# Sixteen tiles' own buffers, values kept beside the transposed tile, and a threshold found in 15 rounds

### What is the reference?

```python
x = x + xattn(layernorm(x), ctx, ctx, mask)         # 16 heads of 8
x = x + attn(layernorm(x), w_q, w_k, w_v, w_o)      # 16 heads, 4 key/value heads, rotary, 32 x 32 scores
# mixture of experts: T = 4096 tokens, E = 8 experts, F = 256
probs = softmax(xt @ Wg)                             # T x E
pT = probs.T
_, top_idx = top_k(pT, T // E)                       # each expert picks its 512 best tokens
sel = zeros((E, T), bool).at[arange(E)[:, None], top_idx].set(True)
masked = where(sel, pT, -inf)
tok2exp = where(sel.any(0), argmax(masked, 0), argmax(pT, 0))
weights = take_along_axis(probs, tok2exp[:, None], 1)[:, 0]
for e in range(E):
    gate = where(tok2exp == e, weights, 0.0)
    out = out + gate[:, None] * (gelu(xt @ W1[e]) @ W2[e])
x = x + out
```

### Which lines change?

Four things change. In self-attention the value projection writes beside the transposed tile in the same PSUM bank, from weights that are zero outside each group's columns (sw_vg), and one copy of ScalarE takes a tile's transposition and the values of the tile before it; the four copies into VB go. The threshold is found in 15 rounds of two bits, with three trial values counted in each, and TensorE's router steps stand at every third quarter of a unit; the matmuls that count the slots stand behind unit 17, not 24. The choice of expert is made for the sorted tiles first and for the dense tiles after the slots are known. The rings go: each row tile, expert weight and result has a buffer of its own, all weights are loaded in one go, and the rows in six groups.

```diff
+    digit = np.concatenate([np.arange(1, 4) * 4 ** r for r in range(14, -1, -1)])
+    digit = np.broadcast_to(digit, (P, digit.size))
...
+        sw_vg = sb("sw_vg", [P, NG, NG * HD])
...
-        xt = sb("xt", [P, 4, P])
+        XV = sb("XV", [P, 4, 2, P])
+        xt = XV[:, :, 0, :]
         KB = sb("KB", [P, 4, BT, NG, SQ])
-        VB = sb("VB", [P, 4, BT, NG, HD])
...
-        NLD = 6
-        XSL = sb("XSL", [P, NLD, ROW])
-        WST = OT[:, 0:NLD * F].rearrange("p (t f) -> p t f", t=NLD)
-        free_n = xn[:, :, :, :].rearrange("p a w c -> p (a w) c")
-        XST, YST = free_n[:, 0:3, :], free_n[:, 3:7, :]
+        XSL = sb("XSL", [P, SLOTS - SORTED, ROW])
+        GROUPS = [0, 1, 4, 8, 12, 16, SLOTS]
+
+        def row(t):
+            return PAY[:, t, :] if t < SORTED else XSL[:, t - SORTED, :]
+
+        def group_of(t):
+            return sum(t >= g for g in GROUPS[1:])
+
+        def expert_w1(t):
+            return OT[:, t * F:(t + 1) * F] if t < T // F else \
+                KB[:, :, :, :, :].rearrange("p k b g q -> p (k b g q)")[:, (t - T // F) * F:(t - T // F + 1) * F]
+
+        def row_out(t):
+            return QD[:, t // 4, t % 4, :, :].rearrange("p h q -> p (h q)") if t < 16 else \
+                SX[:, t // 4 - 4, 4 * (t % 4):4 * (t % 4) + 4, :].rearrange("p n k -> p (n k)")
+
+        XST = xn[:, 0, 0:3, :]
...
-            def load_rows(t):
-                if t >= NLD:
-                    sp.wait_ge(st_row[t % 4], 16 * ((t - NLD) // 4 + 1))
-                sp.dma_start(XSL[:, t % NLD, :], rows_in[t * P:(t + 1) * P, :]).then_inc(ld_row[t % NLD], 16)
-
-            def load_weights(t):
-                if t >= NLD:
-                    sp.wait_ge(s_h, t - NLD + 1)
-                sp.dma_start(WST[:, t % NLD, :], W1[bass.ds(own[t], 1), :, :].rearrange("a c f -> c (a f)"))\
-                    .then_inc(ld_row[t % NLD], 16)
-
             sp.wait_ge(s_own, 1)
             own = [sp.value_load(OWN[0:1, t:t + 1], min_val=0, max_val=E - 1) for t in range(SLOTS)]
-            sp.wait_ge(f_late, 4 * (NLD * F // 512))
-            for t in range(NLD):
-                load_weights(t)
+
+            sp.wait_ge(f_late, 4 * (E + E // 2))
+            for t in range(SLOTS):
+                sp.dma_start(expert_w1(t), W1[bass.ds(own[t], 1), :, :].rearrange("a c f -> c (a f)")).then_inc(ld_w, 16)
             sp.wait_ge(sent, 16 * SORTED)
-            for t in range(NLD):
-                load_rows(t)
-            for g in range(LATE - 1):
+            for k, (a, z) in enumerate(zip(GROUPS, GROUPS[1:])):
+                dst = PAY[:, a:z, :] if a < SORTED else XSL[:, a - SORTED:z - SORTED, :]
+                sp.dma_start(dst, rows_in[a * P:z * P, :].rearrange("(k p) c -> p k c", p=P)).then_inc(ld_row[k], 16)
+            for g in range(LATE):
                 sp.wait_ge(f_late, (g + 1) * (4 * E))
                 store(g)
-            for t in range(NLD, SLOTS):
-                load_weights(t)
-                load_rows(t)
-                if t == 2 * NLD:
-                    sp.wait_ge(f_late, LATE * (4 * E))
-                    store(LATE - 1)
             sp.wait_ge(st_out, 16 * LATE)
-            for k in range(4):
-                sp.wait_ge(st_row[k], 16 * ((SLOTS - k + 3) // 4))
+            sp.wait_ge(st_row, 16 * SLOTS)
...
-            def evac_xt(t, j):
-                act.wait_ge(a_tr, t + 1)
-                wait_reuse(act, a_v, t - 3)
-                nc.scalar.activation(xt[:, j, :], psum[0][:, 0:P], ACT.Copy).then_inc(a_xt, 1)
+            def evac_xv(t, j):
+
+                if static(t) and t == 0:
+                    act.wait_ge(a_tr, 1)
+                else:
+                    act.wait_ge(a_v, t)
+                wait_reuse(act, a_o, t - 4)
+                parts = slice(0, 1) if static(t) and t == 0 else slice(0, 2)
+                nc.scalar.activation(XV[:, j, parts, :],
+                                     psum[0][:, 0:2 * P].rearrange("p (a c) -> p a c", a=2)[:, parts, :], ACT.Copy)\
+                    .then_inc(a_xt, 1)
+
+            def evac_last_values(t, j):
+                if static(t) and t == NT - 1:
+                    act.wait_ge(a_v, NT)
+                    act.wait_ge(a_o, NT - 4)
+                    nc.scalar.activation(XV[:, NT % 4, 1, :], psum[0][:, P:2 * P], ACT.Copy).then_inc(a_xt, 1)
...
-            def own_values(t, j):
-                act.wait_ge(a_v, t + 1)
-                wait_reuse(act, a_o, t - 3)
-                for g in range(NG):
-                    rows = slice(g * 32, g * 32 + 32)
-                    last = nc.scalar.activation(VB[rows, j, :, g, :],
-                                                psum[1][rows, 0:P].rearrange("p (b k d) -> p b k d", b=BT, k=NG)
-                                                [:, :, g, :], ACT.Copy)
-                last.then_inc(a_vb, 1)
...
             def self_values(t, j):
 
-                wait_reuse(pe, a_vb, t)
+                wait_reuse(pe, a_xt, t + 1)
                 for b in range(BT):
-                    for g in range(4):
-                        last = mm(psum[1][32 * g:32 * g + 32, 32 * b:32 * b + 32],
-                                  xt[:, j, b * SQ:(b + 1) * SQ], sw_v[:, :])
+                    for g in range(NG):
+                        last = mm(psum[0][32 * g:32 * g + 32, P + 32 * b:P + 32 * b + 32],
+                                  xt[:, j, b * SQ:(b + 1) * SQ], sw_vg[:, g, :])
                 last.then_inc(a_v, 1)
...
-                                  VB[:, j, b, :, :].rearrange("p h d -> p (h d)"),
+                                  XV[:, (j + 1) % 4, 1, b * SQ:(b + 1) * SQ],
...
-            def expand(i, e):
+                    between()
+
+            def expand(i, e, between):
                 u = i * E + e
                 pe.wait_ge(f_g, u * FC + FC)
                 if not (isinstance(u, int) and u < 2):
@@ -1237,9 +1249,12 @@
                     for j in range(FC):
                         last = mm(psum[4 + e % 2][:, t * P:(t + 1) * P], HT[e % 2][j][:, t * P:(t + 1) * P],
                                   w2_s[:, e, j, :], start=(j == 0), stop=(j == FC - 1))
-                last.then_inc(f_y, 1)
-
-            nb = len(bits)
+                    if t == 3:
+                        last.then_inc(f_y, 1)
+                    if t % 2:
+                        between()
+
+            nb = len(places)
...
-                    last = mm(psum[7][:, 0:1], same[:, :], cnt[:, :])
+                    last = mm(psum[7][:, 0:3], same[:, :], cnt[:, :])
...
-            k = 0
+            passed = [0]
+
+            def between():
+
+                passed[0] += 1
+                if passed[0] % 3 == 0 and passed[0] // 3 < steps:
+                    router_step(passed[0] // 3)
+
+            router_step(0)
             for u in range(LATE * E):
                 if u % E == 0:
-                    hidden(u // E, 0)
+                    hidden(u // E, 0, between)
                 if u % E + 1 < E:
-                    hidden(u // E, u % E + 1)
-                if k < steps:
-                    router_step(k)
-                    k += 1
-                expand(u // E, u % E)
-                if k < steps:
-                    router_step(k)
-                    k += 1
-                if u == 24:
+                    hidden(u // E, u % E + 1, between)
+                expand(u // E, u % E, between)
+                if u == 17:
                     router_step(steps)
...
                 pe.wait_ge(s_xt, t + 1)
                 if t < 4:
+                    pe.wait_ge(ld_w, 16 * SLOTS)
                     pe.wait_ge(f_g, LATE * E * FC)
                 wait_reuse(pe, s_g, t - 3)
                 for j in range(FC):
                     last = mm(psum[t % 4][:, j * P:(j + 1) * P],
-                              WST[:, t % NLD, j * P:(j + 1) * P], XST[:, t % 3, :])
+                              expert_w1(t)[:, j * P:(j + 1) * P], XST[:, t % 3, :])
...
-            for k, bit in enumerate(bits):
-                V.tensor_scalar(cmpf, prt, thr[:, :].bitcast(F32), 0.0, ALU.is_ge, ALU.add,
-                                accum_out=cnt[:, :]).then_inc(t_dve, 1)
-
-                nxt = V.tensor_scalar(thr_next[:, :], thr[:, :], bit_next(bit), None, ALU.bitwise_xor)
-                nxt.then_inc(dve_c, 1)
-                chain[0] += 1
-                dve.wait_ge(t_pe, 2 + k)
-                link(V.tensor_scalar(bit_off[:, :], psum[7][:, 0:1], CAP - 0.5, float(1 << bit),
-                                     ALU.is_lt, ALU.mult))
-                link(V.tensor_tensor(thr[:, :], thr_next[:, :], bit_off[:, :], ALU.bitwise_xor))
-            nb = len(bits)
+            nb = len(places)
+
+
+
+            for r, place in enumerate(places):
+                now = digits[:, 0, :] if r == 0 else trial[:, :]
+                for k in range(3):
```

(133 more changed lines are left out.)

### Where does the old version spend its time?

How to read it: one execution, slowest core, us unless ns; L and a number is a source line. 1 busy time by engine, 2 the same in 40 slices (tenths; PEclk the granted TensorE clock), 3 DMA queues, 4 the chain that set the end, 5 groups by cost and what they waited for, 6 DMA issues and landing times.

```text
span 871.5 us, 28358 instructions
## 1 busy us (share of the span) xinstructions
PE 735.8 (84%) x9332; PEld 595.1 (68%) x9332; DVE 629.8 (72%) x1489; ACT 544.8 (63%) x1773; POOL 373.9 (43%) x373
## 2 busy tenths in 40 slices
PE   4474999999999999999995759999969999993554
PEld 2253677777777777777774648888859988893554
DVE  5444899999999999999996667887766444368411
ACT  2352777778787877777782469999953544451221
POOL 1340564555554544554432957676643000033333
PEclk9886999999999999999999889999975999997786
DMA  6567444444444444444300200000000000015241
GB/s 154 87 137 159 79 86 87 96 93 92 86 90 91 90 87 93 89 87 88 62 1 20 80 1 3 3 1 0 2 3 1 1 1 1 2 44 163 83 130 56
DMA packets 186733, 55.09 MB, mean 63 GB/s; under 512 B 147228, under 2 KB 185376, under 8 KB 186674
## 3 DMA queue, kind: packets, MB, share of 16 engines
q1 hardware_dynamic: 183872, 50.74, 27.9%
q0 software_dynamic: 1504, 3.17, 1.1%
q10 hardware_dynamic: 1298, 0.40, 0.2%
HBM read 46.95 MB, written 7.77 MB: 63 GB/s over the span
## 4 chain that ended last, share of the span: by engine, by line
PE 44%; ACT 14%; SPq 13%; issue 12%; DVE 7%; POOL 4%; DMA 4%; ACTq 1%; POOLq 0%; DVEq 0%
PE energy L448 20%; PE bank L448 14%; PE bank L451 11%; SPq L479 8%; ACT PR L611 6%; ACT KB L713 3%; DVE STAT L1419 2%; SPq L485 2%; POOL rows_in L933 2%; DMA XSL<-rows_in 1%; ACT xn L674 1%; ACT VB L702 1%; DMA out<-xn,XSL 1%; POOL SX L871 1%; ACT xt L680 1%
## 5 line engine op out<-in xcount | busy, mean ns | idle before, releaser
L611 ACT ACTIVATE PR<-energy,STAT 128x256 f32<-128x256 f32 x512 | 234.4, 483 | 108.2 <-DVE STAT L1419 108.2
L1419 DVE TENSOR_REDUCE STAT<-energy 128x512 f32 (+1 forms) x256 | 164.1, 684 | 26.4 <-PE energy L448 26.1
L451 PE MATMUL bank<-ident,PR 128*128 128x128 f32 x1024 | 152.0, 282 | 22.6 <-DVE PT L1436 18.6
L1436 DVE COPY PT<-bank 128x512 f32<-128x512 f32 x256 | 161.6, 670 | 0.8 <-PE bank L451 0.6
L451 PEld LDWEIGHTS bank<-ident,PR 128*128 128x128 f32 x1024 | 109.1, 141 | 53.6 <-issue 41.1
L797 POOL TENSOR_TENSOR QB<-QT,headmask 128x512 f32<-128x512 f32 x32 | 33.3, 1039 | 195.0 <-DMA MK<-in_mask_BxSxS_ik 132.3
L611 ACT ACTIVATION_READ_ACCUMULATOR PR<-energy,STAT (+1 forms) x512 | 110.6, 216 | 0.0
L804 POOL TENSOR_SCALAR MZ<-MK 128x512 bf16<-128x512 int32 x64 | 94.1, 1488 | 0.0
L448 PEld LDWEIGHTS bank<-wv_s,CT 128*128 128x128 f32 x512 | 67.9, 194 | 32.6 <-issue 32.0
L448 PE MATMUL bank<-CT,wk_s 128*128 128x512 f32 x128 | 67.4, 609 | 6.1 <-DVE CT L1443 6.1
L448 PE MATMUL bank<-PT,VT 128*32 128x128 f32 x2048 | 69.2, 276 | 0.0
(11 more groups left out here) (243 smaller groups left out, 1427.0 us busy)
## 6 DMA issues: line engine op xcount, KB each, us to landing
CX<-in_ctx SPq DMA_DIRECT2D x512, 32.0 KB, 2.6
MK<-in_mask_BxSxS_ik SPq DMA_DIRECT2D x128, 128.0 KB
rows_in<-fill SPq DMA_DIRECT2D x1, 2967.0 KB, 19.4
XSL<-rows_in SPq DMA_DIRECT2D x23, 129.0 KB, 2.4
OT<-in_L_ffn_W SPq DMA_DIRECT2D x23, 128.0 KB, 2.4
X<-in_x SPq DMA_DIRECT2D x4, 512.0 KB, 7.6
VLT<-v_last SPq DMA_DIRECT2D x4, 512.0 KB, 9.3
w_s<-in_L_ffn_W SPq DMA_DIRECT2D x1, 1024.0 KB, 5.9
```

The costliest lines, as they stand in the source:

```text
L451: return nc.tensor.transpose(o, i, ident[0:n, 0:n])
L611: nc.scalar.activation(PR[:, b, g, :], EB[:, g, e * KEYS:(e + 1) * KEYS], ACT.Exp, bias=STAT[:, bass.ds(t, 1), b, 1, g:g + 1].rearrange("p ...
L1419: V.tensor_reduce(STAT[:, bass.ds(t, 1), b:b + 2, 1, g:g + 1].rearrange("p a b g -> p (a b g)"), EB[:, g, :].rearrange("p (e k) -> p e k", ...
L1436: V.tensor_copy(PT[:, k % 2, e, 2 * half:2 * half + 2, :].rearrange("p g k -> p (g k)"), psum[1 if e else 7]).then_inc(ev_t, 1)
```

### How fast was the old version?

| quantity | value |
|---|---|
| median of three runs | 872.04 us |
| the profiled execution | 873.32 us |
| its span in the trace | 871.5 us |
| TensorE (PE) busy | 735.8 us, 84% |
| VectorE (DVE) busy | 629.8 us, 72% |
| ScalarE (ACT) busy | 544.8 us, 63% |
| GpSimd (POOL) busy | 373.9 us, 43% |
| mean granted TensorE clock | 0.929 |

### What was expected?

ScalarE was taken to pace self-attention, router steps to hold TensorE in the dense stage, the ring to slow the row stage; 8 + 4 + 14 + 25 is 51 us, from 872 to 821 us, between 808 and 838 us.

### Faster or slower?

Faster: a run takes 4.3% less time than it did.

The changed kernel takes 834.98 us (832.59 to 838.47, four runs) where the kernel before takes 872.87 us beside it: ratio 0.9565, 95% interval 0.9521 to 0.9609. It is 37.9 us faster. The profiled execution of it took 835.87 us, its span is 834.1 us, 37.4 us under the 871.5 us of before.

What follows compares the result with a forecast made beforehand.

Steps and rivals of the forecast that it cites:

- this term: Row stage: without the ring 35 us for 23 tiles in place of 59.6 us, 25 us less.
- The forecast of 35 us for the new stage: Row stage without the ring: 5 us to fill and 22 times 1.35 us per scatter.
- the idle time of 14.3 us before the first row tile goes: Between dense stage and row tiles: slots over 20 us earlier, scatter of sixteen rows ends inside dense stage; 14 us gained.
- 8 us were counted: Self-attention: ScalarE's copies into VB go, TensorE binds before all is given back; 0.24 us per tile over 32 tiles.
- The rival: Self-attention: shared bank chains TensorE and ScalarE, 6.0 us per tile, 61 us more, 890 us in all; slower with 0.03.
- 4 us were counted: Dense stage: 15 of 34 router steps go, 3 us; last four steps further apart, perhaps 2 us; together 4 us.

### Why was the prediction right, and where a step failed?

The forecast was 821 us (808 to 838) and the kernel takes 835 us. The direction is right and the time lies in the range, but of 51 us forecast 38 came, and one step of the sum failed.

- **The main cause is the end of the rings.** Before, loaded rows sat in six buffers and results in four, and a row load waited until the scatter of four tiles earlier had landed (2.26 us), then took 2.01 us itself with TensorE standing behind it: scatters went in fours with 5.5 us of waiting between, 27.6 us over five such waits. With this part of the change alone (a buffer of its own for each row tile, weight and result, weights loaded in one go, rows in six groups) the kernel took 844.27 us, 28.3 us less than before, of the 37.9 us of the whole change. The rest is, by the stages of the traces and not by runs of their own, 7.3 us of self-attention and 2.2 us of the dense stage.
- **The size of this term was too small, by a misread row.** The forecast took the scatter at 864.04 us in the chain of waits for the last one and counted 59.6 us for the row stage. It is the 21st of 23; the last starts at 867.03 us, the stage takes 62.5 us, and 4.5 us lie behind it, not 7.5. The forecast of 35 us for the new stage was good: 33.6 us, of them 28.5 us from the first to the 23rd scatter, about 1.29 us each. So the term is 28.9 us, not 25 us. Only the longest pieces of the chain had been read, and the last two scatters are not among them; the timeline of GpSimd has all 23.
- **The step that failed: "the idle time of 14.3 us before the first row tile goes".** It was read as waiting for the scattered rows, since it came behind them. It stayed at 14.0 us although the slots came 30.5 us earlier. It is 23 register loads of expert numbers, 0.70 us apart, in TensorE's own queue behind the dense stage; the kernel before has them too, from 788.1 to 803.7 us, right ahead of its first row tile at 804.49 us. With those loads left out the idle time was gone and the kernel took 815.77 us; with the same loads set one by one between the dense matmuls it took 817.7 us, with the whole computation. These 14 us are as much as the forecast missed by, 821 against 835 us, but that they match is luck: the row stage gave 3.9 us more than counted, and self-attention, the dense stage and the stretch ahead of both gave 3.8 us less. The page called the wait "issue", which means that nothing it shows released the engine; that was the sign not to credit it to a transfer.
- **The earlier slots therefore gave little.** With the counting matmuls put back seven units the kernel took 837.21 us against 834.98 us, intervals overlapping; the idle time grew by 4.4 us, then ended by the transfer. They pay only once the register loads are out of the way, by what the traces show: with the early slots and the loads gone TensorE went from the dense stage to the row tiles with no wait, while with the late slots the transfer landed 18.4 us behind the dense stage. The late slots were not run with the loads out of the way.
- **Self-attention came close to the forecast, in part by luck:** 8 us were counted, 7.3 us measured. ScalarE's four copies of 183 ns per tile went, and then TensorE set the pace: four steady tiles take 14.94 us in place of 16.30 us, some 0.35 us per tile where 0.24 us were counted. But from the first tile's projection to the sixth's it took 19.3 us in place of 16.8 us, which took 2.5 us of that back. The rival, that the shared bank would chain the two engines to 6 us per tile, did not come about: ScalarE waits for the values for 8.4 us over 16 tiles, but TensorE is busy 57.9 of the 60 us.
- **The dense stage gave 2.2 us where 4 us were counted.** The first router step had moved ahead of the first dense matmuls, where TensorE waits 3.03 us for the softmax. With that step put behind the first-layer matmuls of the first unit this stretch took 2.3 us less, which makes 4.5 us less than before the change, and the kernel took 831.08 us, a difference whose intervals overlap. The forecast had not looked at the place of that step.

In sum: 7.3 + 2.2 + 0.3 + 28.9 us less and 1.3 us more in a stretch that varies from run to run are the 37.4 us between the spans.

### What carries over to other kernels?

A ring whose slot is freed only by the end of a long chain (compute, scatter, reload) shows as bursts with gaps between. Here the gaps held 27.6 us, and taking the ring away gave 28.3 us. How long a burst is depends on what the reload waits for, not on the number of slots alone: with six row buffers the scatters came in fours, as the loads waited for the scatter of four tiles earlier. So read that wait in the program before you pay for more buffers. A wait that the profile gives to "issue" is to be explained before it is counted as gain: look for register loads, here 23 in a row for 14 us, and set them singly between long queued work. When a producer is moved earlier, ask which other in-order queue still stands between it and the consumer.

### What did the runs show of the hardware?

A register load held TensorE's queue for 0.70 us from one to the next when 23 stood in a row (779.8 to 795.2 us), and 0.63 us in SyncE's (743.6 to 757.5 us); each is shown as busy for only 0.3 us. Set singly between matmuls they cost TensorE's array nothing that the trace shows (37.00 of 37.00 us busy). In the changed kernel its queue had started the first of the 23 loads at 779.8 us, 2.2 us before its matmuls ended. The Trainium skill, in "DMA: Bandwidth & Descriptors", section "Latency and other measured facts", gives a floor of about 600 ns for a `tensor_load`; this trace agrees, with 0.63 and 0.70 us from one load to the next.

The indirect scatter of one tile of 128 rows took GpSimd about 1.29 us from start to start without a pause (0.98 us and 0.30 us between). With own buffers it sets the pace of the row stage: 28.5 of its 33.6 us. A scatter landed 2.26 us after its start, and the load of a row tile took 2.01 us.
